# Attention with one PSUM bank for products of v, squares in PSUM, four load places, reciprocals by broadcasting loads, and the normalising products on Pool

### What is the reference?

```python
xn = _layernorm(x, axis=-1)
x = x + _L1_attn_ref(xn, L1_attn_w_qkv, L1_attn_w_o, L1_attn_log_scale) \
      + _L1_ffn_ref(xn, L1_ffn_w_gate, L1_ffn_w_up, L1_ffn_w_down)
...
# attention, 16 heads of 64
scores = jnp.einsum('bhqd,bhkd->bhqk', q, k) / math.sqrt(D_HEAD)
scores = jnp.where(causal[None, None], scores, -jnp.inf)
attn = jax.nn.softmax(scores, axis=-1)
out = jnp.einsum('bhqk,bhkd->bhqd', attn, v)
...
# MLP: each product quantises both sides, blocks of 16 along the last dimension
scale = jnp.maximum(jnp.max(jnp.abs(xb), axis=-1, keepdims=True) / 6.0, 1e-12)
q = _GRID[jnp.searchsorted(_MID, jnp.abs(xb / scale))] * jnp.sign(xb / scale) * scale
h = jax.nn.silu(fp4_linear(x, w_gate)) * fp4_linear(x, w_up)
return fp4_linear(h, w_down)
```

### Which lines change?

- The products of v use one PSUM bank (4), the sums bank 5. ScalarE copies the products out one unit earlier (kt == 0), into one of 10 places instead of 8, and also copies the sums to SBUF at the end of each block c; the inversion reads that copy.
- The reciprocals go to a scratch in HBM and come back by loads that broadcast a row of 512 over 64 partitions, 2 for each group, into 3 places. The spreading products are gone.
- The product of outputs and reciprocals moves from VectorE to Pool, SBUF only; the last 8 groups are normalised in the stage of gate and up.
- The squares of the quantising in attention go to PSUM banks 6 and 7, one place instead of two in SBUF.
- Raw values of the quantising have four load places in attention instead of three, and loads are issued two steps ahead.
- The first three tile pairs of gate and up run over slabs 0 to 6 first, so that the last slab is needed later.

```diff
     ("wg_scr", (IF, DM), BF16), ("wu_scr", (IF, DM), BF16), ("wd_scr", (DM, IF), BF16),
-    ("hq_scr", (T, IF), BF16),
+    ("hq_scr", (T, IF), BF16), ("rcp_scr", (64, 512), F32),
 ]
...
-    ("q_w", 128, 3 * 1024, BF16, 173 * K), ("q_v", 128, 3 * 1024, F32, 179 * K), ("q_sq", 128, 2 * 1024, F32, 191 * K),
+    ("q_w", 128, 3 * 1024, BF16, 173 * K), ("q_v", 128, 3 * 1024, F32, 179 * K),
     ("q_r", 128, 2 * 1024, F32, 199 * K),
...
-    ("avT", 128, 8 * T, BF16, 44 * K), ("prob", 128, 4 * 1024, BF16, 141 * K), ("av_s", 128, 8 * 512, F32, 149 * K),
-    ("rcp_s", 128, 512, F32, 165 * K), ("c_pick", 128, 512, F32, 167 * K), ("c_comb", 128, 72, BF16, 169 * K),
+    ("avT", 128, 8 * T, BF16, 44 * K), ("prob", 128, 4 * 1024, BF16, 141 * K), ("av_s", 128, 10 * 512, F32, 149 * K),
+    ("q_v3", 128, 1024, F32, 169 * K), ("rcp_s", 128, 512, F32, 191 * K), ("rcp_b", 128, 3 * 512, F32, 193 * K),
+    ("c_comb", 128, 72, BF16, 140 * K),
 
...
+def q_place(P, k):
+
+    if KD + 3 <= k < NQ:
+        i = (k - KD) % 4
+        return P.t["q_v3"][:] if i == 3 else slot(P.t["q_v"], i, 1024)
+    return slot(P.t["q_v"], k % 3, 1024)
+
+
 def inverses(P, k, w):
...
         pool.wait_ge(P.sem("q_rounded"), k - 2)
-    pool.tensor_tensor(blocks(slot(P.t["q_v"], k % 3, 1024)[:, 0:w], w), blocks(src, w), rs,
+    pool.tensor_tensor(blocks(q_place(P, k)[:, 0:w], w), blocks(src, w), rs,
                        Alu.mult).then_inc(P.sem("q_v"), 1)
...
-def q_square(P, act, k, w, sq, slots):
+def q_square(P, act, k, w, sq):
 
     act.wait_ge(P.sem("q_v"), k + 1)
-    if k >= slots:
-        act.wait_ge(P.sem("q_rounded"), k - slots + 1)
-    act.activation(sq[:, 0:w], slot(P.t["q_v"], k % 3, 1024)[:, 0:w], Act.Square, scale=F_S).then_inc(P.sem("q_sq"), 1)
+    if k >= 1:
+        act.wait_ge(P.sem("q_rounded"), k)
+    act.activation(sq[:, 0:w], q_place(P, k)[:, 0:w], Act.Square, scale=F_S).then_inc(P.sem("q_sq"), 1)
 
...
 def q_round(P, dve, k, w, sq):
-    v, sq = slot(P.t["q_v"], k % 3, 1024)[:, 0:w], sq[:, 0:w]
+    v, sq = q_place(P, k)[:, 0:w], sq[:, 0:w]
     dve.wait_ge(P.sem("q_sq"), k + 1)
...
 def sq_q(P, k):
-    if k < KD - 1:
-        return P.bank(4, 2)
-    return slot(P.t["q_sq"], k % 2, 1024)
+    return P.bank(4 if k < KD - 1 else 6, 2)
 
...
 def call_v(P, k):
-    return slot(P.t["q_v"], k % 3, 1024)[:, 0:CALLS[k][3]]
+    return q_place(P, k)[:, 0:CALLS[k][3]]
 
...
     src, i, o, w = CALLS[k]
-    if k >= 3:
+    if KD + 4 <= k:
+        sp.wait_ge(P.sem("q_rounded"), k - 3)
+    elif 3 <= k < KD + 3:
         sp.wait_ge(P.sem("q_rounded"), k - 2)
...
 def step_sync(P, sp, p):
-    if p + 1 < NQ:
+    if p <= KD:
         call_load(P, sp, p + 1)
+    if KD <= p < NQ - 2:
+        call_load(P, sp, p + 2)
     if 3 <= p < NQ + 3:
...
     if 1 <= p < NQ + 1:
-        q_square(P, act, p - 1, CALLS[p - 1][3], sq_q(P, p - 1), 1 if p < KD else 2)
+        q_square(P, act, p - 1, CALLS[p - 1][3], sq_q(P, p - 1))
     if p + 1 < NT:
...
     pe.wait_ge(P.sem("at_exp"), V + 1)
-    if kt == 0 and g >= 2:
-        pe.wait_ge(P.sem("at_taken"), g - 1)
+    if kt == 0 and g >= 1:
+        pe.wait_ge(P.sem("at_taken"), g)
     if kt == 0 and dc == 0:
-        pe.wait_ge(P.sem("at_inverted" if c else "at_consts"), max(c, 1))
+        pe.wait_ge(P.sem("at_summed" if c else "at_consts"), max(c, 1))
     lo = first_query(c, kt)
...
         at = kt * 1024 + (2 * dc + hh) * 64
-        pe.matmul(P.bank(4 + g % 2)[64 * hh:64 * hh + 64, lo:512], t["v_s"][:, at:at + 64],
+        pe.matmul(P.bank(4)[64 * hh:64 * hh + 64, lo:512], t["v_s"][:, at:at + 64],
                   slot(t["prob"], (2 * V + hh) % 8, 512)[:, lo:512], start=(kt == 0), stop=(kt == 4 * c + 3))
     for hh in range(2):
-        mm = pe.matmul(P.bank(6)[64 * hh:64 * hh + 64, lo:512], t["c_comb"][:, 7 - dc:71 - dc],
+        mm = pe.matmul(P.bank(5)[64 * hh:64 * hh + 64, lo:512], t["c_comb"][:, 7 - dc:71 - dc],
                        slot(t["prob"], (2 * V + hh) % 8, 512)[:, lo:512],
...
-def spread_bank(P, g):
-
-    return P.bank(7 if g < 24 else 6 + g % 2)
-
-
-def att_spread(P, pe, g):
-
-    dc = g % 8
-    pe.wait_ge(P.sem("at_inverted"), g // 8 + 1)
-    if g >= 1:
-        pe.wait_ge(P.sem("at_norm"), g if g <= 24 else g - 1)
-    for hh in range(2):
-        r = slice(64 * hh, 64 * hh + 8)
-        mm = pe.matmul(spread_bank(P, g)[64 * hh:64 * hh + 64, :], P.t["c_pick"][r, dc * 64:dc * 64 + 64], P.t["rcp_s"][r, :],
-                       start=True, stop=True)
-    mm.then_inc(P.sem("at_spread"), 1)
-
-
 def att_tensor(P, pe):
...
             att_av(P, pe, g, V - 2, kt)
-            if g >= 8 and kt == 2 * (g // 8 + 1):
-                att_spread(P, pe, g - 8)
 
...
     act.wait_ge(P.sem("at_av"), unit0(g) + 4 * (g // 8 + 1))
-    if g >= 8:
-        act.wait_ge(P.sem("at_norm"), g - 7)
-    act.copy(slot(P.t["av_s"], g % 8, 512), P.bank(4 + g % 2)).then_inc(P.sem("at_taken"), 1)
+    if g >= 10:
+        act.wait_ge(P.sem("at_norm"), g - 9)
+    act.copy(slot(P.t["av_s"], g % 10, 512), P.bank(4)).then_inc(P.sem("at_taken"), 1)
+
+
+def att_sums(P, act, c):
+
+    act.wait_ge(P.sem("at_av"), unit0(8 * c + 7) + 4 * (c + 1))
+    if c >= 1:
+        act.wait_ge(P.sem("rcp_out"), 32 * c)
+    act.copy(P.t["rcp_s"][:], P.bank(5)).then_inc(P.sem("at_summed"), 1)
 
...
                            Act.Exp, bias=P.t["shf_p"][:, g:g + 1], scale=0.125).then_inc(P.sem("at_exp"), 1)
-            if kt == 1 and g >= 1:
+            if kt == 0 and g >= 1:
                 att_take(P, act, g - 1)
+                if g % 8 == 0:
+                    att_sums(P, act, c - 1)
             for p in at.get(V, ()):
...
     att_take(P, act, 31)
+    att_sums(P, act, 3)
 
...
 def att_gpsimd(P, pool):
-    for p in range(KD, NQ + 1):
-        step_gpsimd(P, pool, p)
+    for g in range(32):
+        for p in att_steps(g):
+            step_gpsimd(P, pool, p)
+        if g >= 9:
+            att_norm(P, pool, g - 9)
+    att_norm(P, pool, 23)
 
...
     dve.memset(t["c_comb"][:], 0.0)
-    for hh in range(2):
-        r = slice(64 * hh, 64 * hh + 8)
-        dve.tensor_copy(t["c_pick"][r, :].rearrange("p (d m) -> p d m", d=8),
-                        t["c_identf"][r, r].rearrange("p (d o) -> p d o", o=1).broadcast_to([8, 8, 64]))
     dve.drain()
...
-    dve.wait_ge(P.sem("at_av"), unit0(8 * c + 7) + 4 * (c + 1))
-    if c >= 1:
-        dve.wait_ge(P.sem("at_spread"), 8 * c)
-    dve.reciprocal(P.t["rcp_s"][:], P.bank(6)).then_inc(P.sem("at_inverted"), 1)
+    dve.wait_ge(P.sem("at_summed"), c + 1)
+    dve.reciprocal(P.t["rcp_s"][:], P.t["rcp_s"][:]).then_inc(P.sem("at_inverted"), 1)
 
 
-def att_norm(P, dve, g):
+def att_norm(P, pool, g):
 
     c, dc = g // 8, g % 8
-    dve.wait_ge(P.sem("at_taken"), g + 1)
-    dve.wait_ge(P.sem("at_spread"), g + 1)
-    dve.tensor_tensor(P.t["avT"][:, dc * T + c * 512:dc * T + (c + 1) * 512], slot(P.t["av_s"], g % 8, 512),
-                      spread_bank(P, g), Alu.mult).then_inc(P.sem("at_norm"), 1)
+    pool.wait_ge(P.sem("at_taken"), g + 1)
+    pool.wait_ge(P.sem(f"rcp_in{g % 3}"), 32 * (g // 3 + 1))
+    pool.tensor_tensor(P.t["avT"][:, dc * T + c * 512:dc * T + (c + 1) * 512], slot(P.t["av_s"], g % 10, 512),
+                      slot(P.t["rcp_b"], g % 3, 512), Alu.mult).then_inc(P.sem("at_norm"), 1)
 
...
             step_vector(P, dve, p)
-        if g >= 8:
-            att_norm(P, dve, g - 8)
-        if g % 8 == 7:
-            att_invert(P, dve, g // 8)
-    for g in range(24, 32):
-        att_norm(P, dve, g)
+            if g % 8 == 0 and g >= 8 and p == att_steps(g)[0]:
+                att_invert(P, dve, g // 8 - 1)
+    att_invert(P, dve, 3)
+
+
+def rcp_store(P, sp, c):
+
+    sp.wait_ge(P.sem("at_inverted"), c + 1)
+    for hh in range(2):
+        sp.dma_start(out=P.d["rcp_scr"][16 * c + 8 * hh:16 * c + 8 * hh + 8, :],
+                     in_=P.t["rcp_s"][64 * hh:64 * hh + 8, :]).then_inc(P.sem("rcp_out"), 16)
+
+
+def rcp_load(P, sp, g):
+
+    c, dc = g // 8, g % 8
+    sp.wait_ge(P.sem("rcp_out"), 32 * (c + 1))
+    if g >= 3:
+        sp.wait_ge(P.sem("at_norm"), g - 2)
+    for hh in range(2):
+        row = 16 * c + 8 * hh + dc
+        sp.dma_start(out=slot(P.t["rcp_b"], g % 3, 512)[64 * hh:64 * hh + 64, :],
+                     in_=P.d["rcp_scr"][row:row + 1, :].broadcast_to([64, 512])).then_inc(P.sem(f"rcp_in{g % 3}"), 16)
 
...
             step_sync(P, sp, p)
+        if g >= 8:
+            if g % 8 == 0:
+                rcp_store(P, sp, g // 8 - 1)
+            rcp_load(P, sp, g - 8)
         if 25 <= g < 31:
...
 def gu_sync(P, sp):
+    rcp_store(P, sp, 3)
+    for g in range(24, 27):
+        rcp_load(P, sp, g)
     for k in range(NU):
         hq_store(P, sp, k)
-        if k in range(1, 9, 2):
-            wd_load(P, sp, k // 2)
+        for g in range(27 + 2 * k, min(29 + 2 * k, 32)):
+            rcp_load(P, sp, g)
+        if k in range(3, 11, 2):
+            wd_load(P, sp, k // 2 - 1)
```

(85 more changed lines are left out.)

### What did one profiled run look like?

One profiled execution on the slowest core, in us unless ns is written; L12 is line 12 of the kernel. 1 busy time (PEld: TensorE's weight loads), 2 busy tenths in 40 slices (PEclk: granted clock), 3 DMA queues, 4 the chain that ended last, 5 costly groups with the idle time before them and its releaser, 6 DMA issues.

```text
span 1950.3 us, 31751 instructions; the slowest of 8 cores (1935.6 to 1950.3 us)
## 1 busy us (share of the span) xinstructions
PE 1564.0 (80%) x9664; PEld 748.5 (38%) x9795; DVE 1526.8 (78%) x1358; ACT 1136.8 (58%) x1524; POOL 1092.4 (56%) x549
## 2 busy tenths in 40 slices
PE   4577777787787726778888788878689999999999
PEld 4344444444444422334322222222134444644444
DVE  6999999999999965789798899988758888761111
ACT  6688888777788743555377788988723333320000
POOL 0289999999999902334565566565525555550000
PEclk9799899888888858899978888999899999999999
DMA  6810010511112166775333343357526422348552
GB/s 161 203 52 23 23 41 26 109 55 55 34 33 66 33 214 148 200 199 162 106 106 110 99 117 114 96 147 159 120 65 151 93 69 60 81 110 186 155 129 86
DMA packets 235512, 204.64 MB, mean 105 GB/s; under 512 B 142097, under 2 KB 188658, under 8 KB 234802
## 3 DMA queue, kind: packets, MB, share of 16 engines
q1 hardware_dynamic: 230546, 193.74, 37.9%
q0 software_dynamic: 4032, 8.72, 2.8%
q10 hardware_dynamic: 768, 0.14, 0.0%
HBM read 111.60 MB, written 58.26 MB: 87 GB/s over the span
## 4 chain that ended last, share of the span: by engine, by line
PE 38%; DVE 20%; issue 14%; DVEq 9%; ACT 7%; DMA 6%; SPq 4%; POOL 2%; ACTq 1%; POOLq 0%
PE ps L1755 14%; DVE h_s L1028 12%; PE ps L1867 7%; DVEq L1083 4%; PE ps L1858 2%; PE ps L1321 2%; PE ps L1518 2%; DMA swp<-raw 2%; PE ps L1539 2%; DVEq L1111 2%; ACT prob L1610 2%; ACT dA_s L890 1%; SPq L1475 1%; PE ps L733 1%; PE ps L1542 1%
## 5 line engine op out<-in xcount | busy, mean ns | idle before, releaser
L1048 POOL TENSOR_TENSOR hc_s<-h_s,C_b 128x1024 bf16<-128x1024 f32 x256 | 549.6, 2148 | 122.7 <-DVE h_s L1028 103.2
L1095 POOL TENSOR_TENSOR q_v<-q_v,q_rs 128x1024 f32<-128x1024 f32 (+1 forms) x84 | 192.9, 2297 | 255.0 <-DVE q_rs L1087 255.0
L1610 ACT ACTIVATE prob<-ps,shf_p 128x1024 bf16<-128x1024 f32 (+1 forms) x320 | 302.9, 996 | 50.3 <-PE ps L1522 31.7
L1133 POOL TENSOR_TENSOR q_w<-q_r,q_am 128x1024 bf16<-128x1024 f32 (+1 forms) x132 | 247.4, 1874 | 134.7 <-DVE q_r L1114 134.7
L890 ACT ACTIVATE dA_s<-delta_b,w_acol 128x1024 bf16<-128x1024 bf16 x256 | 289.8, 1138 | 53.0 <-DVE h_s L1028 53.0
L1028 DVE TENSOR_TENSOR_SCAN h_s<-dA_s,carry,ps 128x1024 f32<-128x1024 bf16 x128 | 289.1, 2324 | 7.6 <-PE ps L733 5.7
L1028 DVE TENSOR_TENSOR_SCAN h_s<-dA_s,ps 128x1024 f32<-128x1024 bf16 x128 | 281.0, 2265 | 11.7 <-PE ps L733 9.2
L733 PE MATMUL ps<-diag,uT_s 128*128 128x128 bf16 x2048 | 172.3, 232 | 137.0 <-DVE h_s L1028 132.3
L733 PEld LDWEIGHTS ps<-diag,uT_s 128*128 128x128 bf16 x2048 | 137.4, 104 | 241.6 <-issue 231.4
L1518 PE MATMUL ps<-qT,kT 64*128 64x512 bf16 (+3 forms) x640 | 126.1, 386 | 90.0 <-ACT prob L1610 82.2
L1774 ACT ACTIVATE g_s<-ps 128x512 f32<-128x512 f32 (+1 forms) x96 | 53.8, 561 | 212.1 <-PE ps L1755 123.8
(11 more groups left out here) (167 smaller groups left out, 2504.4 us busy)
## 6 DMA issues: line engine op xcount, KB each, us to landing
q_v<-w_gate SPq DMA_DIRECT2D x22, 512.0 KB, 4.0
q_v<-w_up SPq DMA_DIRECT2D x22, 512.0 KB, 4.0
hq_scr<-q_w SPq DMA_DIRECT2D x40, 256.0 KB, 2.3
xa<-x SPq DMA_DIRECT2D x16, 512.0 KB, 11.2
C_b<-c_scr SPq DMA_DIRECT2D x32, 256.0 KB, 7.1
xp_s<-x SPq DMA_DIRECT2D x16, 512.0 KB, 5.0
x_scr<-xp_s SPq DMA_DIRECT2D x16, 512.0 KB, 3.2
q_v<-x_scr SPq DMA_DIRECT2D x16, 512.0 KB, 4.8
```

What stands on the lines that cost most here:

```text
L1048: pool.tensor_tensor(slot(P.t["hc_s"], s % 5, HF), slot(P.t["h_s"], s % 3, HF), slot(P.t["C_b"], n, HF), Alu.mult).then_inc(P.sem("sc_hc"), 1)
L1095: pool.tensor_tensor(blocks(slot(P.t["q_v"], k % 3, 1024)[:, 0:w], w), blocks(src, w), rs, Alu.mult).then_inc(P.sem("q_v"), 1)
L1133: pool.tensor_tensor(blocks(slot(P.t["q_w"], k % 3, 1024)[:, 0:w], w), blocks(slot(P.t["q_r"], k % 2, 1024)[:, 0:w], w), am, Alu.mult).the ...
L1610: act.activation(both_heads(slot(P.t["prob"], V % 4, 1024), lo), both_heads(P.bank(2 * (V % 2), 2), lo), Act.Exp, bias=P.t["shf_p"][:, g:g ...
```

### How long did it take before?

| | before |
|---|---|
| median of 3 runs | 1952.15 us (1951.97 to 1954.98) |
| profiled execution, its own time | 1952.15 us |
| its span (slowest core) | 1950.3 us |
| spans of the 8 cores | 1935.6 to 1950.3 us |
| TensorE busy, share of the span | 1564.0 us, 80% |
| VectorE busy | 1526.8 us, 78% |
| ScalarE busy | 1136.8 us, 58% |
| Pool busy | 1092.4 us, 56% |
| first scores product starts, core 0 | at 972.36 us |
| first product of gate and up starts | at 1414.87 us |
| in 1000 to 1050 us: PE, DVE, ACT, POOL busy | 39.11, 44.19, 38.57, 28.73 us |
| in 1250 to 1300 us: PE, DVE, ACT, POOL busy | 42.05, 47.65, 48.22, 33.74 us |
| in 1500 to 1550 us: PE, DVE, ACT, POOL busy | 49.79, 40.32, 14.79, 27.30 us |

### What did the forecast say?

Attention and its handover were taken as bound by TensorE and ScalarE passing scores and exponentials to each other. Savings of 22 + 6 + 4 - 2 = 30 us, plus about 2 us, gave 1920 us, range 1899 to 1941.

### Faster or slower?

The edit saved 1.8% of the run time.

The changed kernel takes 1919.36 us against 1952.26 us for the kernel before (medians of 4 runs each): ratio 0.9824, 95% interval 0.9806 to 0.9841, or 33 us faster. Some executions of every kernel have the cores of one die at a lower granted clock and take some per cent longer (2023.39 us is one of the four of the changed kernel); ratios and intervals leave them out, and for the kernel of experiment 4 they leave a single time.

A forecast was written before the change was run, and what follows sets the result against it.

The forecast's parts named there:

- Path against busy time: In attention, squares in PSUM save 58 us of VectorE's work, almost none of it path by itself.
- 28 us of such waits: In attention, ScalarE's 19.1 us ahead of the squares and a late wait of 9.16 us; 22 us counted as saved.
- Spreading products: In attention, 24.7 us of TensorE's work goes; 6 us counted, as ScalarE has most of its idle time elsewhere.
- Handover from attention to the products of gate and up: The last slab's wait of 2.73 us and a spread of 3.10 us leave the path; 4 us counted.
- The way of the reciprocals: In attention, four copies of the sums at about 0.6 us each add 2 us to ScalarE.
- these multiplications: Pool gains 32 multiplications, about half the rounding product's work each; Pool is far from full, results needed only much later.
- One bank for the products of v: In attention, TensorE waits for each copy, but scores run two units ahead; nothing counted.
- The strongest way to the other side: In attention, single-bank stalls, ScalarE waiting for roundings and new load waits give 1965 us; chance of slower 0.07.
- forecast sum of 32 us: Whole change: 30 us from the counted terms, and about 2 us from exponentials less disturbed by late squares.

The follow-up runs named there:

- experiment 4: The changed kernel with the first three tile pairs of gate and up run over all eight slabs in order; 1923.84 us, one profiled execution, no interval.

### Why was the prediction right?

**The outcome and its cause.** The change made the kernel 33 us faster (1952.26 to 1919.36 us), where 1920 us was forecast. The largest single cause that a run isolates is that the squares of the quantising stand in PSUM. In kernels that leave out the reciprocals, squares in two places in SBUF, as the kernel before had them, cost 13.7 us more than squares in PSUM (1916.35 against 1902.70 us). With the squares in SBUF in the one place that the new layout leaves, and the old load places, the kernel took 1953.26 us and the gain was gone; against the kernel with only the load places put back that is 28 us, but a part of it is the loss of the second place. The mechanism is in the trace: with both inputs in SBUF the rounding of VectorE and the products of Pool took turns (2.3 us instead of 1.2, and 2.44 instead of 1.87 on the mean over attention), so Pool's product came late, ScalarE waited 30.3 us ahead of its squares, and the exponentials stood behind them. After the change that wait is 6.0 us. The Trainium skill, page "SBUF — State Buffer", section "SBUF: two separate sides", states that a VectorE operation with two SBUF inputs and a GpSimd operation that reads SBUF contend for a shared port pair, an exclusive lock that whichever starts first holds for the whole instruction. This trace agrees: beside VectorE's operation Pool's product was 0.72 us longer (2.65 us against 1.93), and VectorE's rounding, begun during Pool's product, ended 1.09 us after it, where the rounding takes 1.22 us without the conflict.

**Path against busy time: right.** The prediction held that 58 us less work for VectorE is almost no path by itself, and that only ScalarE's waits ahead of the squares count. VectorE lost 83 us of busy time in attention (389.42 to 306.11, of which 16.3 us are the normalising products that moved to Pool) and attention became 25 us shorter. Of 28 us of such waits 22 were counted as saved, by PSUM and the load places together; over all of attention the trace of the slowest core shows 24.3 (30.3 to 6.0), and the mean over the 8 cores 21.8 (29.1 to 7.3). Of the two causes the load places are the small one: with three places and the later loads put back alone the kernel took 5.7 us more by medians, within the noise, and 2.4 us more in attention.

**Spreading products: counted 6 us, low.** These are the products by which TensorE copied the reciprocals over the partitions. With 84 of the 96 left out of the kernel before it was 9.9 us faster. They take TensorE's turn for about 1 us each time, while ScalarE's next exponential waits for scores: its waits ahead of exponentials fell from 49.5 to 43.5 us in that kernel, and those ahead of the squares from 29.1 to 25.5 us (means over the 8 cores).

**Handover from attention to the products of gate and up: counted 4 us, low.** What follows attention became 8.1 us shorter, and 12.4 us shorter where the reciprocals are left out too (532.3 to 519.9 us). The prediction read one group of spreading products of 3.10 us beside the wait of 2.73 us for the last slab. But the kernel before had three such groups there (start, length, instruction):

```profile
1421.10 3.10 PE L1561 MATMUL ps<-rcp_s,c_pick 8*64 8x512 f32 x12
1429.37 3.10 PE L1561 MATMUL ps<-rcp_s,c_pick 8*64 8x512 f32 x12
1435.96 1.93 PE L1561 MATMUL ps<-rcp_s,c_pick 8*64 8x512 f32 x8
```

Together they are 8.1 us of TensorE's time, beside the wait for the slab; one row had been read for a group that repeats. That these spreads were the path there is read from the trace: no run left them out alone. Running the first products over all eight slabs in order again brought back a wait of 5.1 us for the last slab and made what follows attention 3.8 us longer in the trace, without a timing that could confirm it.

**The way of the reciprocals: counted 2 us for copies of the sums, and here the prediction failed most.** The busy time was right: four copies, 2.4 us. But the way of the reciprocals as a whole costs 11 us: without copies, inversions, stores and loads the changed kernel took 1902.70 us (ratio 0.9767 against 0.9824, each with some 0.002 on either side). 7.0 us of it lies in attention: the copies are 2.4 us, and ScalarE's waits ahead of the squares 7.3 us with the reciprocals and 3.3 without (means over the 8 cores). Whether the inversions of 3.3 us on VectorE or the loads make the squares late was not tried; in the slowest core the longest such wait, 3.46 us, began 2 us after VectorE had stood 2.24 us for a load of raw values.

4.3 us of it lies behind attention, where the last reciprocals are still on their way and Pool works in order. The longest wait there cost next to nothing. Pool stood 19.55 us for a broadcast row, but without the reciprocals it stands 19.44 us for VectorE in the same place, and its first product of gate and up starts 17.6 us after the last scores product there, against 17.6 to 18.8 us in the changed kernel. The delay comes from the shorter waits behind it: Pool's fourth such product starts 36.9 to 38.5 us after the last scores product without the reciprocals and 42.7 to 45.4 us with them. Pool in the changed kernel, then in the one without reciprocals (start, length, instruction, idle time before it in brackets):

```profile
1403.34 1.27 POOL L1649 TENSOR_TENSOR avT<-av_s,rcp_b 128x512 bf16<-128x512 f32 x1 [19.55 <-DMA rcp_b<-rcp_scr]
1404.57 1.93 POOL L1104 TENSOR_TENSOR q_v<-hh_s,q_rs 128x1024 f32<-128x1024 f32 x1
...
1420.07 1.27 POOL L1649 TENSOR_TENSOR avT<-av_s,rcp_b 128x512 bf16<-128x512 f32 x1 [4.42 <-DMA rcp_b<-rcp_scr]
...
1429.94 1.27 POOL L1649 TENSOR_TENSOR avT<-av_s,rcp_b 128x512 bf16<-128x512 f32 x1 [3.58 <-DMA rcp_b<-rcp_scr]
```

```profile
1393.77 1.93 POOL L1104 TENSOR_TENSOR q_v<-hh_s,q_rs 128x1024 f32<-128x1024 f32 x1 [19.44 <-DVE q_rs L1096]
```

What TensorE waited for in the stage of gate and up, again with and without the reciprocals:

```profile
PE ps L1772 <- DVE hh_s L1824: 8.9, 6, 2.5
```

```profile
PE ps L1756 <- DVE hh_s L1806: 5.5, 5, 2.0
```

The prediction said that these multiplications are needed only much later, and looked at their results; it did not look at what stands behind them in Pool's order.

**One bank for the products of v: counted nothing, not borne out.** The prediction held that the scores run two units ahead and hide TensorE's wait for each copy. ScalarE's wait ahead of its copies grew by 3.9 us (0.6 to 4.5). And the first 8 groups, from the first scores product to the eighth copy, took 51.5 us where the kernel before took 45.7, although the copy now comes one unit sooner. Each of the runs with one bank shows it (50.5 to 51.5 us, with squares in PSUM or in SBUF, with and without reciprocals), and the run that keeps two banks and leaves out spreads does not (45.7 us; all means over the 8 cores). In the stretch from 10 to 50 us after the first scores product the granted clock was 0.50, the level of 1.2 GHz, in every core of the changed kernel, and 0.67 to 0.80 in those of the kernel before. Before (slowest core), and after (slowest core):

```profile
982.00:1022.00 40.00, 31.34 (x226) 10.79 (x224) 35.54 (x29) 30.83 (x43) 23.04 (x12) 0.78 0.38 115
```

```profile
981.00:1021.00 40.00, 35.53 (x204) 10.84 (x202) 25.56 (x25) 26.87 (x37) 20.64 (x11) 0.50 0.40 121
```

No run put the second bank alone back, so that the single bank is the cause is likely and not shown.

**The strongest way to the other side, 1965 us.** It did not come: ScalarE waited for a rounding 6 times and 6.0 us in all, not at each of 60 steps. Its two priced terms, 0.6 us for 32 groups and 0.5 us for 60 steps, are 49 us, which from 1920 us gives 1969 us before any wait of loads, so the sum did not give the 1965 us stated.

**The balance.** Going from the kernel before to the changed one in measured steps: all changes but PSUM squares, and with the reciprocals left out, 1948.26 (the kernel before on the chip of these runs) to 1916.35 us, -32; squares to PSUM, -13.7; the reciprocals, +11. That is -35, against a measured -33 (-34 by the ratio), with an uncertainty of some 4 us for each step. The steps are differences of the same ratios, so they add up by construction and do not check each other; the first holds the spreads, the handover, the load places, the single bank and the move of the normalising products together. The forecast sum of 32 us was therefore close partly by luck, because its misses cancel: 4 us too little gain for spreads and, with the reciprocals counted by themselves, 8 us for the handover; 9 us too little cost for the reciprocals, and some 6 us in the first groups that it did not count.

### What carries over to other kernels?

Where a VectorE operation and Pool work side by side, look at the shortest and the mean time of the same form: 1.22 and 2.4 us for one shape was a conflict here, and moving one input to PSUM removed it for this pair of operations on both engines. It pays as far as it shortens a wait of the engine that sets the pace, here less than a third of VectorE's saved 83 us, and a single buffer can make it worse: back in SBUF the squares cost 28 us with one place (beside the reciprocals) and 13.7 us with two (without them). A helper path through HBM is not costed by its busy time: ask what stands behind its consumer in program order, and whether that engine would have stood idle anyway, as it did for all but some 1 us of the 19.55 us here. Count every repetition of a group of rows.

### What did the runs show of the hardware that was not expected?

- Pool's own product slows down as well as VectorE's operation: 2.44 us on the mean over attention with VectorE's inputs both in SBUF, 1.87 us with one in PSUM. The prediction had only the rounding.
- TensorE's products took longer too where late squares held up ScalarE: with the squares back in SBUF in one place, against the same kernel with squares in PSUM, the granted clock over attention was 0.82 instead of 0.86, and the same products took 343 us of TensorE instead of 329.
- VectorE's scaling of the maxima, 65 elements a partition from SBUF, rose from 591 to 878 ns in the changed kernel. This did not come with the PSUM squares: over both widths its mean was 683 ns before and 932 after, and 896 and 946 ns in the two kernels with squares back in SBUF, against 873 and 944 ns in those that differ only by squares in PSUM. Which other change brought it was not tried. The row after:

```profile
L1093 DVE TENSOR_SCALAR q_am<-q_am 128x65 f32<-128x65 f32 x50 | 43.9, 878 | 3.8
```
